# Last expert and head of an eight-core attention-and-experts kernel: rows fetched ahead, sums behind, rotor and routing moved

## The edit

In expert 7 the x tiles are loaded 4 at first and then 4 ahead of the projection, in place of 13 at once. The gather of a tile is issued two tiles ahead of the tile's projection (`fetch_rows`), and its addition and store stand behind the next tile's projection (`add_rows`). The projection is spread as 8 tiles over the first layer and 8 over the first pass of the second layer, in place of 11 and 5. The fetch and the sum of expert 7's rows stand 6 and 4 steps later in the second pass.

In the head the rotors' angles are computed in two blocks of four, behind the tiles 4 and 8, whose place is beside a router pass; their sines are taken at tile 12. Routing of the first 12 tiles stands behind the last tile, ahead of the last two router passes; the matmuls that build the lists stand behind those passes and write one PSUM bank in place of three. The gather of expert 0's rows is issued right behind the lists, and the weights and slots (`weigh`, for all 16 tiles at once) come later. The masks and counters have separate columns for the two parts of the routing.

```diff
-    def rotor(j):
-
-        q = slice(j * LR, (j + 1) * LR)
-        r = rot[:, (2 * j + 1) * LR:(2 * j + 2) * LR]
-        t = V.op(lambda e: e.tensor_scalar(
-            pth[:, q], tau[:], cf[:, FC + j:FC + j + 1], None, ALU.mult), t_set)
+    def rotor(j0, n):
+
+        q = slice(j0 * LR, (j0 + n) * LR)
+        r = ap(rot, (2 * j0 + 1) * LR, [[KT * 2 * LR, P], [2 * LR, n], [1, LR]])
+        w3_ = lambda t_: ap(t_, j0 * LR, [[KT * LR, P], [LR, n], [1, LR]])
...
-    acc = [yb[0], yb[2], yb[3]]
-
-    def lines_up(i, place, *toks):
-
-
-        t = V.op(lambda e: e.tensor_scalar(poh[i][:], iot[:], place, None, ALU.is_equal), *toks)
+    acc = yb[2]
+
+    def mark(i, place, *toks):
+
+        return V.op(lambda e: e.tensor_scalar(poh[i][:], iot[:], place, None, ALU.is_equal),
+                    *toks)
+
+    def lines_up(i, t):
+
+
         for a in range(3):
             t_m = T.op(lambda e, a=a: e.matmul(
-                acc[a][0:RT, 0:2 * NE], poh[i][:, a * RT:(a + 1) * RT],
-                ohp[:, i * 2 * NE:(i + 1) * 2 * NE], start=(i == 0), stop=(i == NLT - 1)), t)
+                acc[0:RT, a * 2 * NE:(a + 1) * 2 * NE], poh[i][:, a * RT:(a + 1) * RT],
+                ohp[:, i * 2 * NE:(i + 1) * 2 * NE], start=(i == 0 and a == 0),
+                stop=(i == NLT - 1), skip_group_check=True), t)
         return t_m
 
     def take_lists(t_m):
-        h = lambda a: idh[0:RT, a * NE:(a + 1) * NE]
-        for a in range(3):
-            t = V.op(lambda e, a=a: e.tensor_scalar(
-                h(a), acc[a][0:RT, NE:2 * NE], float(P), None, ALU.mult), t_m)
-        for a in range(3):
-            t = V.op(lambda e, a=a: e.tensor_tensor(
-                h(a), acc[a][0:RT, 0:NE], h(a), ALU.add), t)
+        part = lambda o: ap(acc, o, [[CH, RT], [2 * NE, 3], [1, NE]])
+        h3 = ap(idh, 0, [[3 * NE, RT], [NE, 3], [1, NE]])
+        t = V.op(lambda e: e.tensor_scalar(h3, part(NE), float(P), None, ALU.mult), t_m)
+        t = V.op(lambda e: e.tensor_tensor(h3, part(0), h3, ALU.add), t)
...
+    def weigh():
+
+        for i0, n in ((0, 12), (12, 4)):
+            t = V.op(lambda e, i0=i0, n=n: e.tensor_tensor(
+                ap(rb, i0 * NE, [[NLT * NE, P], [NE, n], [1, NE]]),
+                ap(ohb, i0 * NE, [[NLT * NE, P], [1, n], [n, NE]]),
+                ap(cf, EC, [[640, P], [0, n], [1, NE]]), ALU.mult))
+        all8 = lambda t_: ap(t_, 0, [[NLT * NE, P], [NE, NLT], [1, NE]])
+        t1 = V.op(lambda e: e.reduce_sum(rd4[:, 0:NLT], all8(rc), axis=AX.X), *t_e)
+        V.op(lambda e: e.reduce_sum(ball[:], all8(rb), axis=AX.X), t)
+        t2 = V.op(lambda e: e.reciprocal(wall[:], rd4[:, 0:NLT]), t1)
+        t_gi[0] = slots(slice(0, NLT), 0.0, t2, LAST)
...
     def load_x(i):
         k = i % NRES
-        rf_t[i] = Y.dma(d_rf[k], lambda e: e.dma_start(
-            resf[k][:], xown[i * P:(i + 1) * P, :]), body_t[63], out_t.get(i - NRES))
+        if i < NLT:
+            rf_t[i] = Y.dma(d_rf[k], lambda e: e.dma_start(
+                resf[k][:], xown[i * P:(i + 1) * P, :]), body_t[63], out_t.get(i - NRES))
 
     def wo_part(i, h):
         c, tt, k = i // 4, i % 4, i % NRES
@@ -782,19 +796,30 @@
             q, b[:], cf[:, RS + i:RS + i + 1], q, ALU.mult, ALU.add), t_m, rf_t[i])
         bank_free[kb] = (t_a,)
         if h == 1:
-            add_rows(i, y_d, t_a)
-            if i + NRES < NLT:
-                load_x(i + NRES)
-
-    def add_rows(i, rows, t_a):
+            rf_t[i] = t_a
+            load_x(i + 4)
+            fetch_rows(i + 2, y_d)
+            if i > 0:
+                add_rows(i - 1)
+            if i == NLT - 1:
+                add_rows(i)
+
+    def fetch_rows(i, rows):
+        if i < NLT:
+            g = i % NYG
+            yr_at[i] = G.dma(d_yg[g], lambda e: e.indirect_dma_start(
+                out=yg[g][:], out_offset=None, in_=rows[:, :],
+                in_offset=bass.IndirectOffsetOnAxis(ap=gidx[:, i:i + 1], axis=0)),
+                d_ys.tok(), d_z.tok(), t_gi[0], yg_t.get(i - NYG), *fx_free)
+
+    yr_at = {}
+
+    def add_rows(i):
 
         k, g = i % NRES, i % NYG
-        t_g = G.dma(d_yg[g], lambda e: e.indirect_dma_start(
-            out=yg[g][:], out_offset=None, in_=rows[:, :],
-            in_offset=bass.IndirectOffsetOnAxis(ap=gidx[:, i:i + 1], axis=0)),
-            d_ys.tok(), d_z.tok(), t_gi[0], yg_t.get(i - NYG), *fx_free)
         yg_t[i] = V.op(lambda e: e.scalar_tensor_tensor(
-            resf[k][:], yg[g][:], wtok[:, i:i + 1], resf[k][:], ALU.mult, ALU.add), t_g, t_a)
+            resf[k][:], yg[g][:], wtok[:, i:i + 1], resf[k][:], ALU.mult, ALU.add),
+            yr_at[i], rf_t[i])
...
-        if i - 1 in groups:
+        if i - 1 in groups and i < NLT - 1:
             turning = group(i - 1)
         evs[i] = put_own(i, got)
         if i in (1, 4, 7, 9):
             feed(loaded[-1][1])
         if i == 11:
             G.dma(d_wkv, lambda e: e.dma_start(w3(wks), wsrc(wk)), loaded[-1][1])
-        if i == 13:
-            route(0, 12)
-        if 2 <= i < 2 + KT:
-            rotor(i - 2)
+        if i in (4, 8):
+            rotor(i - 4, 4)
+        if i == 12:
+            rotor_sines()
+    route(0, 12)
+    turning = group(14)
     late = group(NLT - 1)
     turn_logits(*turning)
     turn_logits(*late)
+    for i in range(12):
+        lines_up(i, t_pos[i])
     t_wkv[0] = G.dma(d_wkv, lambda e: e.dma_start(w3(wvs), wsrc(wv)))
     fh_norm(0, 1)
+    route(12, 4)
+    for i in range(12, NLT):
+        t_m = lines_up(i, t_pos[i])
+    take_lists(t_m)
+    load_xs(0)
     turn_rows(0)
     turn_rows(1)
-    t_gi[0] = route(12, 4)
+    fh_norm(2, 3)
+    weigh()
     xsT_free[0] = t_gi[0]
     yb_free[:] = [t_gi[0]] * 4
-    load_xs(0)
     for _ in range(NRING - 4):
         feed()
-    rotor_sines()
-    fh_norm(2, 3)
     turn_rows(2)
     turn_rows(3)
+    turn_xs(0)
     fh_norm(4, 5)
...
-    load_xs_all = lambda: [load_x(i) for i in range(NRES)]
+    load_x4 = lambda: [load_x(i) for i in range(4)]
...
-        7: W(0, 11),
+        7: W(0, 8),
...
-        6: US(61, 64) + [load_wo, U(64), load_xs_all],
-        7: W(11, 16),
+        6: US(61, 64) + [load_wo, U(64), load_x4],
+        7: W(8, 16),
...
-        if e_ + 1 < NE:
+        if e_ == NE - 1:
+            fix.append((2, lambda: (fetch_rows(0, y_d), fetch_rows(1, y_d))))
+        else:
             fix.append((9, lambda e_=e_: load_xs(e_ + 1)))
...
-            stage2(e_, spread(second[e_], NCT - 4, [(NCT, fetch_last),
-                                                    (NCT + 16, lambda: last_rows(0))]))
+            stage2(e_, spread(second[e_], NCT, [(NCT + 6, fetch_last),
+                                                    (NCT + 20, lambda: last_rows(0))]))
```

More of the change, by code:

```diff
@@ L164, in build_program @@
     m4, _ = sb("m4", 2)
-    ra, rb, rc, rm = [sb("r%s" % c, 12 * NE, F32, xsT_off + 384 * k)[0]
+    ra, rb, rc, rm = [sb("r%s" % c, NLT * NE, F32, xsT_off + 512 * k)[0]
                       for k, c in enumerate("abcm")]
-    ohb, inc, car = [sb("r%s" % c, 12 * NE, BF16, xsT_off + 1536 + 192 * k)[0]
+    ohb, inc, car = [sb("r%s" % c, NLT * NE, BF16, xsT_off + 2048 + 256 * k)[0]
                      for k, c in enumerate("oic")]
@@ L232, in build_program @@
     V.op(lambda e: e.memset(bnd[:], 0.0))
-    V.op(lambda e: e.memset(rm[:], 1.0))
+    t = V.op(lambda e: e.memset(rm[:], 1.0))
+    V.op(lambda e: e.memset(ap(rm, 0, [[NLT * NE, P], [12, NE]]), 0.0), t)
+    V.op(lambda e: e.memset(ap(rm, 12 * NE, [[NLT * NE, P], [4, NE]]), 0.0), t)
     t_ini = V.op(lambda e: e.memset(zrow[:], 0.0))
@@ L246, in build_program @@
     t_r = [None]
-    def rotor(j):
-        q = slice(j * LR, (j + 1) * LR)
-        r = rot[:, (2 * j + 1) * LR:(2 * j + 2) * LR]
-        t = V.op(lambda e: e.tensor_scalar(
-            pth[:, q], tau[:], cf[:, FC + j:FC + j + 1], None, ALU.mult), t_set)
+    def rotor(j0, n):
+        q = slice(j0 * LR, (j0 + n) * LR)
+        r = ap(rot, (2 * j0 + 1) * LR, [[KT * 2 * LR, P], [2 * LR, n], [1, LR]])
+        w3_ = lambda t_: ap(t_, j0 * LR, [[KT * LR, P], [LR, n], [1, LR]])
+        for j in range(j0, j0 + n):
+            t = V.op(lambda e, j=j: e.tensor_scalar(
+                pth[:, j * LR:(j + 1) * LR], tau[:], cf[:, FC + j:FC + j + 1], None, ALU.mult),
+                t_set)
         t = V.op(lambda e: e.tensor_scalar(
@@ L257, in rotor @@
         t = V.op(lambda e: e.scalar_tensor_tensor(
-            r, pn[:, q], -C1, pth[:, q], ALU.mult, ALU.add), t)
-        t = V.op(lambda e: e.scalar_tensor_tensor(r, pn[:, q], -C2, r, ALU.mult, ALU.add), t)
+            r, w3_(pn), -C1, w3_(pth), ALU.mult, ALU.add), t)
+        t = V.op(lambda e: e.scalar_tensor_tensor(r, w3_(pn), -C2, r, ALU.mult, ALU.add), t)
         t_r[0] = V.op(lambda e: e.tensor_scalar(r, r, PI_LO, -PI_LO, ALU.min, ALU.max), t)
@@ L391, in put_own @@
         return ev
-    xn32_free, lgT_free = [None], [None]
+    xn32_free, lgT_free, lgT_done = [None], [None], [None]
```

(73 more changed lines are left out.)

## The program it belongs to

```python
xn = layernorm(x)
# attention: k = exp(1j * 10 * (xn @ Wk)), v = xn @ Wv, rotors = exp(1j * t * freqs)
out_pos   = real(cumsum(v * rotors) * conj(rotors)) / sqrt(t)
out_assoc = real(cumsum(v * conj(k_shifted)) * k) / sqrt(t)
attn = (0.5 * out_pos + 0.5 * out_assoc) @ Wo
# experts
probs = softmax(xn @ gate_w); idx = argmax(probs); w = probs[idx]
ffn = sum over e of (idx == e) * w * (gelu(xn @ w1[e] + b1[e]) @ w2[e] + b2[e])
return x + attn + ffn      # x: 4 x 4096 x 1024; w1: 8 x 1024 x 4096; w2: 8 x 4096 x 1024
```

## Where the time went without the edit

| | before |
|---|---|
| timed, median of 3 (lowest, highest) | 1206.07 us (1195.59, 1244.49) |
| the profiled execution: time, span of the slowest core | 1187.31 us, 1185.3 us |
| spans of the 8 cores | 1168.4 to 1185.3 us |
| mean granted TensorE clock (1.0 is full) | 0.898 to 0.905 |
| busy: TensorE, VectorE, ScalarE, GpSimd | 940.1, 763.8, 598.0, 159.3 us |
| moved by the core's DMA, mean rate | 199.69 MB, 168 GB/s |
| chain that ended last: TensorE, VectorE, issue, DMA | 39%, 20%, 15%, 15% |
| TensorE busy, 1020 to 1040 us | 5.64 of 20 us |
| TensorE busy, 1040 to 1060 us | 18.91 of 20 us |

### Profiler output for the unedited kernel

One profiled execution on the slowest core, in us unless ns is written; L12 is line 12 of the kernel. 1 busy time (PEld: TensorE's weight loads), 2 busy tenths in 40 slices (PEclk: granted clock), 3 DMA queues, 4 the chain that ended last, 5 costly groups with the idle time before them and its releaser, 6 DMA issues.

```text
span 1185.2 us, 18891 instructions; the slowest of 8 cores (1168.4 to 1185.3 us)
## 1 busy us (share of the span) xinstructions
PE 940.1 (79%) x6296; PEld 611.1 (52%) x6296; DVE 763.8 (64%) x1953; ACT 598.0 (50%) x1014; POOL 159.3 (13%) x184
## 2 busy tenths in 40 slices
PE   2676589799899999989789869986997743576794
PEld 2333356465666666666556547654764531243453
DVE  5745445766646545899959998999899960222241
ACT  4442677659875885675457446744664420111000
POOL 0000121001112111021103101210121100111111
PEclk9786689999989999999889979998999876788897
DMA  7799799995999999999999999999999998777782
GB/s 189 201 215 200 175 160 186 157 157 104 169 145 159 178 185 160 164 172 164 173 177 178 162 164 178 169 161 150 164 169 160 148 184 261 175 167 144 133 205 77
DMA packets 123780, 199.69 MB, mean 168 GB/s; under 512 B 4757, under 2 KB 70693, under 8 KB 123680
## 3 DMA queue, kind: packets, MB, share of 16 engines
q0 software_dynamic: 107056, 151.64, 84.4%
q1 hardware_dynamic: 16624, 46.80, 11.9%
HBM read 321.18 MB, written 17.90 MB: 286 GB/s over the span
## 4 chain that ended last, share of the span: by engine, by line
PE 39%; DVE 20%; issue 15%; DMA 15%; ACT 6%; SPq 1%; POOL 1%; DVEq 0%; ACTq 0%; POOLq 0%
PE yb L910 12%; PE wb L855 10%; PE wb L608 9%; DMA ring<-w 7%; DMA yg<-ys,gidx 6%; DVE pp L710 5%; PE wb L401 3%; PE wb L772 2%; DVE pp L716 2%; DVE pp L713 2%; DMA ys<-xsr 2%; DVE pp L736 1%; SPq L765 1%; PE wb L373 1%; PE wb L569 1%
## 5 line engine op out<-in xcount | busy, mean ns | idle before, releaser
L855 PE MATMUL wb<-xsT,ring 128*128 128x288 bf16 x2048 | 276.7, 293 | 77.4 <-DVE resf L781 53.5
L910 PE MATMUL yb<-hT,ring 128*128 128x288 bf16 x2048 | 280.7, 293 | 19.2 <-ACT yT L925 17.3
L855 PEld LDWEIGHTS wb<-xsT,ring 128*128 128x128 bf16 x2048 | 202.4, 100 | 148.6 <-issue 85.1
L910 PEld LDWEIGHTS yb<-hT,ring 128*128 128x128 bf16 x2048 | 202.9, 100 | 89.1 <-issue 27.2
L310 POOL DMA_DIRECT2D ring<-w x128 | 105.6, 828 | 854.1 <-PE wb L855 396.2
L865 ACT ACTIVATE hT<-wb,cfs 128x288 bf16<-128x288 f32 x256 | 118.6, 502 | 159.8 <-PE wb L855 159.1
L608 PE MATMUL wb<-xT,wks 128*128 128x512 bf16 x384 | 96.9, 398 | 8.9 <-ACT hT L865 8.9
L637 ACT ACTIVATE cs<-cs 128x512 f32<-128x512 f32 x64 | 40.3, 630 | 119.5 <-DVE cs L631 119.5
L654 DVE COPY cs<-bnd 128x2 f32<-128x2 f32 x64 | 11.3, 176 | 131.1 <-ACT cs L639 130.1
L608 PE MATMUL wb<-xT,wvs 128*128 128x512 bf16 x384 | 92.8, 386 | 0.0
L710 DVE TENSOR_TENSOR_SCAN pp<-pp,cpos,one 128x256 f32<-128x256 f32 x128 | 89.0, 736 | 3.8 <-DVE pp L716 0.5
(11 more groups left out here) (150 smaller groups left out, 1279.6 us busy)
## 6 DMA issues: line engine op xcount, KB each, us to landing
ring<-w POOLq DMA_DIRECT2D x128, 1024.0 KB, 20.5
xt<-xown SPq DMA_DIRECT2D x16, 512.0 KB, 6.5
xt<-xfh SPq DMA_DIRECT2D x16, 512.0 KB, 9.9
resf<-xown SPq DMA_DIRECT2D x16, 512.0 KB, 21.2
out<-resf SPq DMA_DIRECT2D x16, 512.0 KB, 2.7
xr<-xnb SPq DMA_DIRECT2D x16, 256.0 KB, 7.5
yg<-xr SPq DMA_DIRECT2D x16, 256.0 KB, 7.8
ys<-xsr SPq DMA_DIRECT2D x7, 576.0 KB, 10.2
```

The lines of the kernel that those rows point to most:

```text
L855: fn = lambda e, kt=kt, b=b, a=a, k=k: e.matmul(b[:, 0:CAP], ring[k][:, (kt % 4) * DM + a * P:(kt % 4) * DM + (a + 1) * P], xsT[:, kt * CA ...
L910: fn = lambda e, d=d, kc=kc, k=k: e.matmul(yb[d][:, 0:CAP], ring[k][:, (kc % 8) * CH + d * P:(kc % 8) * CH + (d + 1) * P], hT[:, kc * CAP: ...
```

## On the chip

The edit saved 3.9% of the run time.

The kernel after takes 1153.72 us (median of 4 runs, 1152.25 to 1200.48) against 1200.97 us of the kernel before (median of 4 runs, 1195.59 to 1244.49; the 1206.07 us above are the median of three of them): a ratio of 0.9609, 95% interval 0.9544 to 0.9675. That is 47 us less. The highest run of each kernel fell into a slower state (in after's, four of the cores were granted a clock of 0.82 to 0.85), and the ratio leaves such runs out.

A forecast was written before the change was run, and what follows sets the result against it. The prediction took the last expert to be held by waits, the gain capped by the DMA's rate: 46 us there plus 8 us from the head, 54 us off 1206, gives 1152 us, 1122 to 1182 us in 8 of 10.

The forecast's parts named there:

- a loop of waits: Last expert: VectorE's sum, gathered rows, ring loads and TensorE wait on each other, four times, 66.6 us in all.
- The four waits should mostly close: Last expert: waits of 18.4, 15.9, 15.9 and 16.5 us mostly vanish, as early gathers are covered by some 17 us of work.
- the term of 46 us: From 930 us to the end: 42 MB at an estimated 200 GB/s take 210 us in place of 256, 46 us gained.
- 17 us gained: Last expert: the store of the previous expert's rows, 25.7 us, falls to a third behind four x tiles.
- the cap: From 930 us: returning all 92 us would need 256 GB/s, so at 200 GB/s only 46 us are gained.
- 8 us at the end: Head: of 15 us taken off the chain, about 8 us reach the kernel's end, as its middle also waits on weight loads.
- 15 us on the chain: Head: masks, sines with the passes around them, and some tiles' rotor blocks leave the chain, 15 us in all.
- The strongest way to the other side: Last expert: DMA queues already full, waits return as weight waits; about 10 us gained or lost, some 1200 us; within 2% 0.08.
- 92 us of waits: Last expert: the four loop waits, 66.6 us, and the previous expert's row store, 25.7 us, not all returnable.

## Review

### Why the prediction came out right, and where its terms were off

The prediction said that the last expert was held by a loop of waits, that opening it would be capped by the DMA's rate, and that the kernel would go from 1206 to 1152 us. It took 1153.72 us, 0.9609 (0.9544 to 0.9675) of the kernel before. The mechanism held; that the time was met within 2 us is in part luck. The kernel before measures 1200.97 us with its fourth run and not 1206, and the gain was 47 us and not 54: the two misses nearly cancel.

**The main cause: the gathers go out ahead, and the holes of the DMA close.** Before, each tile's gather stood on the GpSimd queue behind two ring loads that waited for TensorE, and VectorE's next sum stood behind the addition that waited for the gather. From 1000 to 1100 us the core moved 15.43 MB at 154 GB/s before and 22.13 MB at 221 GB/s after. From the beginning of the last expert to the end it took 216.5 us before and 183.6 us after, in the mean of eight cores: 33 us. With each gather put back behind its own projection, and all else as after, it took 205.9 us there, and the kernel 0.9807 of before: some 22 of the 33 us (16 us by the medians, 24 us by the ratios) are the gathers going ahead, with the additions a tile behind. The other 10.6 us were not parted between the even spread of the projection and the order of the x tiles. The last expert's part alone gave 0.9678 (0.9624 to 0.9733), the head's part alone 0.9899 (0.9873 to 0.9924).

**"The four waits should mostly close" was wrong in itself, and harmless.** VectorE's waits for gathered rows went from 103.2 to 69.8 us on core 4; seven of them stay. The prediction set some 17 us of other work against a gather of about 17 us, but on the fuller queues a gather took 30.6 us to land (median from 960 to 1120 us; 16.5 before). Its price did not rest on the waits, though: it capped the gain by the bytes of the stretch from 930 us, 42 MB at an estimated 200 GB/s in 210 us, 46 us gained. Measured on core 4, they passed at 191 GB/s in 220 us (164 GB/s in 255 us before). Full queues moved 217 GB/s from 960 to 1120 us, but the last 30 us, in which expert 7's rows are fetched, summed and stored, ran at a DMA share of 0.31, as the last 36 us of before did (0.33). So the term of 46 us measured 33 us in the traces and about 38 us by the timed run of that part alone. That the bytes now set the time, one run bears out: storing only half of each row, 4.2 MB less, took 12.6 us off the last expert and 19 us off the median. That more lead gives little is weaker: additions one tile further behind took 2 us off the last expert (ratio 0.9618 against 0.9609), but with the same four buffers for rows, whose number was never changed.

**The store behind four x tiles in place of 13, "17 us gained", was mis-sized.** The store of the previous expert's rows did become shorter (25.7 to 12.1 us, 13.6 us and not 17). But with 13 x tiles loaded at once again the kernel took 1153.92 us, and 187.4 us from the last expert's beginning against 183.6: about 4 us. The x tiles have to move anyway, and in that run those that came early moved at 250 GB/s from 960 to 1000 us, where after moved 206. This term stood inside the cap, so the total didn't suffer.

By the Trainium skill, page "DMA: Bandwidth & Descriptors", section "Issuing engines are not separate DMA queues", transfers of all issuing engines run on the same 16 DMA engines and interleave. The traces agree: with both queues full, from 1000 to 1100 us, their shares add up to 107.5%, and a ring load issued after 960 us and before 1120 us took 39.5 us to land (median of ten), where it took 17.1 us before (median of nine).

**The head: 8 us at the end was about right, 15 us on the chain was not.** Expert 0's gather goes out 6.9 us earlier (mean of eight cores), so about 7 us were there where the prediction had 15; the rows that it read show 3.4 us of masks and 2.0 us of sines, and the rest was an estimate. The last expert begins 4.9 us earlier over the profiles with the new head. The head's part alone gave 12 us (9 to 15); on top of the changed last expert it gave 0.9609 in place of 0.9678, and these intervals overlap. So more of the lead arrived than the prediction allowed, and two misses met in its 8 us. Why the lead shrinks from 7 us to 5 on the way is open: on core 4 TensorE's waits for weights between 150 and 950 us grew from 11.1 to 14.6 us, on core 3 they fell from 11.2 to 9.6 us, and core 3 kept its lead (the last expert begins 12.1 us earlier there, and 0.2 us later on core 4).

**The strongest way to the other side**, full queues that only turn waits for rows into waits for weights, happened only in part. Gathers and ring loads did take longer to land, but the queues had room: their share was 72% from 1000 to 1100 us before, and no wait for weights is among TensorE's six longest in the last expert after. The line of tenths for a slice of 30 us reads 7 there, and shows no hole; forty slices of 2.5 us show them.

### What to carry to other kernels

Where a queue issues in program order, a small gather behind loads that wait for the consumer of that gather closes a loop; issue it before those loads, some tiles ahead, and take its result behind the next tile's work. Price such a change by the bytes of the stretch over the rate that full queues reach, with what cannot be filled at the end taken apart, and not by the sum of the waits: here 92 us of waits were in reach, and 33 to 38 us came. Once the DMA was full here, the order of the x tiles was worth about 4 us, 4.2 MB less were worth 13 to 19 us, and additions one tile further behind were worth 2 us with the same buffers.

### What the runs showed of the hardware

- With stores, x tiles, gathers and weight loads mixed, a core moved 217 to 221 GB/s over 160 and 100 us, while stretches of weight loads in the middle of the kernel (slices 25 to 33 of the page of after) show 156 to 175 GB/s at the same full share.
- The landing time of a transfer was no measure of its cost: from 960 to 1120 us ring loads went from 17.1 to 39.5 us and gathers from 16.5 to 30.6 us in the faster kernel.
- TensorE's granted clock, a mean of 0.67 from 1000 to 1040 us before (its lower level, 1.2 GHz, in part of it), rose to 0.91 after, where TensorE was busy 33.87 of these 40 us in place of 17.91; what that gave back wasn't measured by itself.
